# Third layer of a graph network: order of ScalarE's penalty and copies of turned weights within one row tile

**Profiler page.** The page is one execution under the profiler, slowest core; times in us unless marked ns, Lnnn a source line. Parts: engine busy times, 40 slices in busy tenths (PEclk is TensorE's granted clock), DMA queues, the critical chain, the costliest instruction groups (busy, mean ns, idle before and its releaser), DMA issues.

```text
span 2070.5 us, 17564 instructions
## 1 busy us (share of the span) xinstructions
PE 1716.4 (83%) x5736; PEld 959.8 (46%) x5736; DVE 1451.8 (70%) x1132; ACT 984.5 (48%) x703; POOL 418.1 (20%) x285
## 2 busy tenths in 40 slices
PE   2989789847666783977778878999989999989998
PEld 1634344322222333866667767444444443434443
DVE  2698998688888869999989892112229999962322
ACT  1121232379999986977777873000014445420000
POOL 1010110201211213123333212300000110117770
PEclk9999989878888896999899899999989999999999
DMA  3976656645544432434334343988840000049994
GB/s 118 326 256 214 228 205 207 205 156 177 183 167 162 166 118 82 163 128 146 146 125 168 136 145 133 313 285 273 281 160 0 0 10 10 0 142 333 363 362 158
DMA packets 155243, 359.79 MB, mean 174 GB/s; under 512 B 8368, under 2 KB 13360, under 8 KB 151104
## 3 DMA queue, kind: packets, MB, share of 16 engines
q1 hardware_dynamic: 145104, 342.38, 47.9%
q0 software_dynamic: 5872, 14.75, 2.1%
q10 hardware_dynamic: 4224, 2.10, 0.3%
HBM read 352.92 MB, written 6.29 MB: 173 GB/s over the span
## 4 chain that ended last, share of the span: by engine, by line
PE 44%; DVE 17%; issue 15%; ACT 14%; POOL 9%; DVEq 1%; DMA 1%; SPq 1%; ACTq 0%; POOLq 0%
PE ps L384 30%; DVE work L1100 5%; ACT adj_ring L715 4%; DVE work_small L916 3%; PE ps L553 3%; PE ps L467 3%; ACT work L675 2%; POOL small L1174 2%; POOL small L1176 2%; DVE adj_ring L979 2%; POOL small L1180 2%; POOL small L1178 2%; ACT work L711 2%; ACT work L663 1%; PE ps L475 1%
## 5 line engine op out<-in xcount | busy, mean ns | idle before, releaser
L384 PE MATMUL ps<-adj_ring,table_a 128*128 128x512 f32 x1024 | 462.7, 609 | 8.6 <-ACT table_a L804 6.6
L384 PE MATMUL ps<-work,table_b 128*128 128x512 f32 x512 | 261.8, 671 | 117.3 <-ACT work L675 117.2
L384 PEld LDWEIGHTS ps<-adj_ring,table_a 128*128 128x128 f32 x1024 | 198.1, 197 | 247.0 <-issue 244.3
L553 PE MATMUL ps<-work 128*128 128x512 f32 x512 | 266.6, 603 | 11.6 <-ACT work L791 5.5
L475 PE MATMUL ps<-work,table_a 128*128 128x256 f32 x1024 | 228.5, 382 | 13.3 <-ACT table_a L615 13.3
L1174 POOL TENSOR_SCALAR small<-small 128x4 f32<-128x4 f32 x24 | 55.2, 2298 | 877.4 <-DVE small L900 877.4
L916 DVE TENSOR_REDUCE work_small<-adj_ring 128x512 f32<-128x4096 f32 x32 | 229.8, 7202 | 1.0
L384 PEld LDWEIGHTS ps<-work,table_b 128*128 128x128 f32 x512 | 108.2, 217 | 263.8 <-issue 178.9
L384 PE MATMUL ps<-adj_ring,table_b 128*128 128x512 f32 x512 | 223.5, 594 | 1.6 <-POOL work L1202 1.6
L475 PEld LDWEIGHTS ps<-work,table_a 128*128 128x128 f32 x1024 | 194.2, 192 | 38.6 <-ACT table_a L615 13.5
L467 PE MATMUL ps<-ident,adj_ring 128*128 128x128 f32 x1024 | 144.8, 302 | 72.5 <-ACT adj_ring L715 46.0
(11 more groups left out here) (152 smaller groups left out, 2041.2 us busy)
## 6 DMA issues: line engine op xcount, KB each, us to landing
adj_ring<-in_adjT SPq DMA_DIRECT2D x250, 1024.0 KB, 5.8
adj_ring<-in_adj SPq DMA_DIRECT2D x32, 2048.0 KB, 7.7
work<-in_adjT SPq DMA_DIRECT2D x3, 2048.0 KB, 13.9
work<-in_inlT SPq DMA_DIRECT2D x8, 512.0 KB, 4.1
table_plain<-h_stage POOLq DMA_DIRECT2D x8, 256.0 KB, 4.3
table_a<-table_plain POOLq DMA_DIRECT2D x1, 2048.0 KB, 13.0
table_scaled<-table_a POOLq DMA_DIRECT2D x4, 512.0 KB, 3.9
work<-table_scaled,work POOLq DMA_INDIRECT x128, 5.1
```

The costliest lines, as they stand in the source:

```text
L384: mm = nc.tensor.matmul(acc(b), G[:, CT * c + k, :], src(c, k), start=(c == 0 and k == 0 and L != 0), stop=(c == NC - 1 and k == CT - 1))
L553: nc.tensor.matmul(bank(j), z_st[u], zT[:, j * BW:(j + 1) * BW], start=True, stop=False)
```

**Old kernel.**

- time, median of 3 runs: 2073.34 us
- profiled execution: own time, span: 2072.22 us, 2070.5 us
- busy: TensorE, VectorE, ScalarE, GpSimd: 1716.4, 1451.8, 984.5, 418.1 us
- copy of a quarter of the turned weights, L725: 128 times, mean 1023 ns
- transpose of one 128 x 128 block, L467: 1024 times, mean 302 ns
- small GpSimd operation, L1174: 24 times, mean 2298 ns

**Computes.**

```python
    def _L2_gnn_ref(inlayer, inlayer2, adj_mat, W1, w2, b2, w3, b3):
        in_fts = jnp.einsum('ne,he->nh', inlayer2, W1)
        f1 = in_fts @ w2 + b2
        f2 = in_fts @ w3 + b3
        logits = f1[:, None] + f2[None, :]
        logits = adj_mat * logits
        bias_mat = -1000000000.0 * (1.0 - (adj_mat > 0).astype(jnp.float32))
        coefs = jax.nn.softmax(jax.nn.leaky_relu(logits, 0.01) + bias_mat, axis=1)
        vals = coefs @ inlayer
        return vals
    ...
    h = jnp.maximum(_layernorm(x, axis=-1), 0.0)
    x = x + _L2_gnn_ref(h, L2_gnn_inlayer2, adj, L2_gnn_W1, L2_gnn_w2, L2_gnn_b2, L2_gnn_w3, L2_gnn_b3)
    h = jnp.maximum(_layernorm(x, axis=-1), 0.0)
```

**Patch.** At every tile of the third layer ScalarE's order becomes: the weights of tile r, the copy of the finished result (at s = 1), the four copies of tile r, and then the penalty of tile r+2. Before, the penalty of tile r+2 stood right behind the weights of tile r. No operation is added or taken out, and the other engines' programs are the same.

```diff
             for r in range(NT):
                 g, s = divmod(r, BT)
                 weights(r)
-                if r + 2 < NT:
-                    penalty(r + 2)
                 if g and s == 1:
                     copy_result(g - 1)
                 copy_weights(r)
+                if r + 2 < NT:
+                    penalty(r + 2)
                 if g == 0 and s == 1:
                     normal_rows(1, NB - 1, table_a)
                 if g and s == 2:
                     normal_rows2(g - 1)
                     copy_turned(2, g - 1)
                 if g and s == 3:
                     last_tables_out(g - 1)
```

**After the run.** Run time went up by 2.0%.

The kernel after took 2116.36 us (median of 4 runs, 2112.8 to 2119.44), the kernel before 2075.53 us in the same comparison (4 runs, 2073.0 to 2077.76). The ratio is 1.0199, with a 95% interval of 1.018 to 1.0218: slower by 41 us. The prediction was 2117 us.

What follows compares the result with a forecast made beforehand. The prediction took a loop through VectorE, GpSimd and ScalarE to bound the third layer. Later penalties less the regained result wait add 5.5 us a group, 33 us in six; with the first group's 11, 44 us: 2117 us, between 2102 and 2131.

Steps and rivals of the forecast that it cites:

- A loop through four engines sets the pace: Third layer, per group of four tiles: VectorE, GpSimd and ScalarE pace it; the change puts four copies on this loop.
- At the fourth tile the penalty comes 6.8 us later: Fourth tile of a group: the penalty waits for transposes of 3.67 and 2.00 us and a 1.02 us copy.
- The result is copied out 3.7 us sooner: Second tile of a group: the earlier copy gives back VectorE's wait, 9.9 us in six groups or 1.6 us each.
- 0.3 us a group: Penalty for the third tile of a group: just late, adding 0.3 us to each group.
- The first group loses 10.9 us: First group, tile 2: a half block on TensorE delays the copies, so tile 4's penalty comes 10.9 us later, VectorE waiting.
- The strongest way to the other side: Six groups: VectorE without waits, TensorE at full speed, some 20 us lost, 2053 us; chance of over 0.3% faster 0.04.
- The rival that a late penalty costs about 1.4 us at every tile: ScalarE, every late tile: copies wait openly for transposes, 41 us over 30 tiles; set up for the experiments, no chance given.

**Why the prediction was right, and where its sums were off.**

The kernel went from 2075.5 to 2116.4 us because ScalarE's four copies of a tile, and the transposes that they wait for, now stand ahead of a penalty that VectorE is already waiting for. In six of the eight groups the layer is one loop: VectorE's logits of the third tile, the result added and its statistics, GpSimd's scale, ScalarE's normalized rows, the weights of the fourth tile, a penalty, and two tiles of logits. The penalty made at the fourth tile came 7.5 us later behind its exponential, and VectorE's wait for such penalties grew from 12.0 to 55.6 us in six groups. With this position alone late the kernel was 27 us slower. In the whole change the six groups lost 32.6 us and the first group 10.8 us, for a reason of its own that stands below.

Point by point:

- *A loop through four engines sets the pace, and ScalarE's idle time in it is not room for the copies.* Right. A group took 61.2 us before and 66.6 us after, with 8.86 us and 8.06 us of ScalarE idle in it for GpSimd. That idle time ends when the scale comes, and the delayed penalty stands behind it.
- *At the fourth tile the penalty comes 6.8 us later: 3.67 us for the first 16 transposes, 2.00 us for the next, 1.02 us for the last copy.* This term was too small; it measured 7.5 us. The granted clock of TensorE was 0.50 of full speed over the 5.6 us ahead of the transposes and 0.57 over the transposes, so most of them ran at the lower of its two levels, 1.2 GHz, where in the group of the kernel before that I had read the second 16 were already at 2.4 GHz. That group stood for four of six; in the other two the second 16 took 3.6 to 3.7 us before the change as well. All 32 took 6.40 us. TensorE had stood idle for 7.5 us ahead of the four small transposes of the normalized rows, and 4.4 us more behind them. The Trainium skill, "TensorE: Matmul & The Clock Gate", section "What's actually happening", says that "the default state is throttled, and activity releases the throttle"; the trace agrees: 0.50 over the stretch with the pauses, and 1.00 over the 4.9 us behind the transposes.
- *The result is copied out 3.7 us sooner, and VectorE's wait of 1.6 us a group for it goes away.* Right in size, by luck in its cause: 9.9 us in six groups became zero, but they did so too with the fourth tiles alone late, where the result is copied out in the old order. What took the wait away is that VectorE, held up at the penalty, reaches the result later. With only the second and third tiles of each group in the new order the kernel was 11 us faster than before (2061.15 us, ratio 0.9941, 0.9921 to 0.9962). That gain came in the four of six passes in which VectorE stood idle when GpSimd began its scale, so that GpSimd took some 10 us for it and not 17.7 us (57.8 to 58.2 us a pass; the other two took 61.6 and 62.2 us). In the full change it is absent: with the first and fourth tiles alone late the six groups took 398.5 us, with all late 399.7 us.
- *0.3 us a group because the penalty that the first tile makes for the third (an even tile's) is just late.* It measured 0.6 us a group, but the kernel before had waited 0.8 us there, which I had not taken off. The errors nearly cancel: +43.6 us at the penalties made at the fourth tiles (40.8 predicted), -1.2 us at those made at the first tiles (+1.8 predicted), -9.9 us at the result, 32.5 us in six groups against the 33 us predicted. The right total owes something to that.
- *The first group loses 10.9 us, since at tile 2 a half block on TensorE holds up the copies.* Right in size: the stretch from GpSimd's first scale of the layer to its second grew by 10.8 us, and VectorE waited 11.06 us at the penalty made there. A half block is TensorE's product of turned weights with the node table; it held up the transposes, and so the copies. But tile 2 is not the only cause. With the old order put back at tile 2 alone only 3.5 us of the stretch came back, as the late penalty made at tile 3 then held VectorE for 8.2 us; with it back at tiles 2, 3 and 4 all 10.8 us came back, and the kernel was 31.5 us slower than the kernel before, not 40.8 us.
- *The strongest way to the other side, 2053 us: TensorE kept busier at full speed, and no waits.* It did not happen; TensorE's idle time grew from 354 to 387 us, and the mean granted clock was 0.928 before and 0.924 after. A gain from a sooner result is possible, as the 11 us show, but it was not there with the penalties of the first and fourth tiles late as well.

The rival that a late penalty costs about 1.4 us at every tile, by the copies' open waits on ScalarE alone, fell by three runs: 27 us with the fourth tiles late, 38 us with the first tiles late, and 11 us gained with the second and third late. ScalarE's idle time ahead of the copies did grow by 47 us in the page, near the 41 us lost, but it does not follow the time: with the second and third tiles late it grew by 8 us while the kernel became 11 us faster, and with the first tiles late by 22 us for 38 us lost.

The costs do not add. Late at the first and the fourth tiles of a group together, the kernel was 35 us slower, not 27 + 38 = 65 us. Each late penalty delays the same engine, and what has been delayed once gets to the next wait later. So the fourth tile's penalty is not the only way to the loss: with the first tiles alone late VectorE waited 48.6 us for their penalties, which cost it 3.6 us when all are late. Of the 2.1 us by which the trace after is shorter behind the scale in the last group, 0.7 us lie in the rest of the third layer (from that scale to the next it is 49.3 us in the kernel before and 48.7 us in the kernel after); the remaining 1.4 us lie in code that did not change, and stay open.

**What to carry to other kernels.**

An engine that runs in order and has idle time on average can still be on the path at one point: ask for each of its instructions who waits for it then, and put first the one that another engine already waits for. A change that is applied to every iteration may be a gain at some and a loss at others; try it by position, since two of four positions gave 11 us here and the others lost 35 us. Try the combination as well: the 11 us were not there once the others were late. When one of several late events is put right and little comes back, the next one shadows it; undo them together before ruling the cause out.

**What the runs showed of the hardware.**

GpSimd's four small operations of 128 x 4 elements take as long as what VectorE does beside them. In the kernel with only the second and third tiles late, VectorE happened to wait for a penalty when GpSimd began. Timeline of that kernel, 1056 to 1063 us:

```profile
1056.54 0.22 POOL L1177 TENSOR_SCALAR small<-small 128x4 f32<-128x4 f32 x1 [23.03 <-DVE small L903]
1056.84 1.04 POOL L1179 TENSOR_TENSOR small<-small,columns 128x4 f32<-128x4 f32 x1
...
1057.86 4.48 DVE L1027 SCALAR_TENSOR_TENSOR adj_ring<-f_bc,small,adj_ring 128x4096 f32<-128x4096 f32 x1 [1.54 <-ACT work L711]
1057.96 4.45 POOL L1181 TENSOR_TENSOR small<-small 128x4 f32<-128x4 f32 x1
```

The first two took 0.22 and 1.04 us while VectorE stood idle. The third started 0.1 us behind the start of a pass of VectorE and took 4.45 us, to the end of that pass; with VectorE idle at the end of the layer the same operation takes 0.20 us. In the kernels before and after, the first operation starts 0.3 us behind the start of a pass of VectorE and takes 4.24 us, the second takes 5.20 us, and the four need 17.7 us of each group, on the loop. The Trainium skill, "SBUF — State Buffer", section "SBUF: two separate sides", states that GpSimd and VectorE share a pair of ports under an exclusive lock: a VectorE operation with two inputs in this memory and a GpSimd operation that reads it take it by turns, each for its whole instruction. VectorE's passes here have two, GpSimd's operations read their 128 x 4 elements there, and the trace agrees. I had read the 17.7 us as the price of the operations. In this kernel the passes of the loop that begin with a scale of some 10 us are about 4 us shorter than those that begin with one of 17.7 us. Whether moving the operations off GpSimd would shorten the loop of the kernel before was not tried.
